# Graph attention kernel: edge lists loaded as rows, in chunks of consecutive edges

### What does this kernel compute?

```python
def _L0_gnn_ref(h, W, a_l, a_r, src, dst):      # N=2500, HEADS=4, 256 features a head
    z = jnp.einsum('ni,hif->nhf', h, W)
    el = jnp.einsum('nhf,hf->nh', z, a_l)
    er = jnp.einsum('nhf,hf->nh', z, a_r)
    e = jax.nn.leaky_relu(el[src] + er[dst], NEG_SLOPE)
    m = jax.ops.segment_max(e, dst, num_segments=N)
    ex = jnp.exp(e - m[dst])
    s = jax.ops.segment_sum(ex, dst, num_segments=N)
    alpha = ex / s[dst]
    out = jax.ops.segment_sum(alpha[:, :, None] * z[src], dst, num_segments=N)
    return out.reshape(N, HEADS * OUT_FEAT)

def _L1_gnn_ref(x, nnz_weight, bias, edge_index):
    row, col = (edge_index[0], edge_index[1])
    W = jnp.zeros((OUTDIM, INDIM), dtype=nnz_weight.dtype).at[row, col].add(nnz_weight)
    return x @ W.T + bias

edge_index = jnp.stack([src, dst])              # src, dst sorted by dst; 80000 edges
h = jnp.maximum(_layernorm(x, axis=-1), 0.0)
x = x + _L0_gnn_ref(h, W, a_l, a_r, src, dst)
h = jnp.maximum(_layernorm(x, axis=-1), 0.0)
x = x + _L1_gnn_ref(h, edge_weight, bias, edge_index)
```

### What was edited?

The windows are loaded by three indirect transfers, in which one partition gets a whole window as a row (80 rows of `dst`, 80 of `src`, 32 of `edge_weight`). They wait until the staging space of the projection's weight, which holds them, is free (`w_lo_ready`). GpSimd converts them, subtracts a slot's first node, and marks places outside the slot; TensorE transposes each block of 128 places to the partitions, and ScalarE copies the results out of PSUM. So chunk c holds 128 consecutive edges; in the ninth chunk the 128 places are permuted (`mixed`, `plain`), which deals consecutive edges over the partitions. VectorE's eight operations on the windows are dropped. In the gathers of attention GpSimd waits for `rows_used` once for three chunks, for the last of the three, where it waited for each. Declarations, semaphores and constants are left out of the diff here.

```diff
@@ -117,8 +117,9 @@
         wparts = work[:, 6240:6672].bitcast(BF16).rearrange("p (n j) -> p n j", j=3)
         wpart = [wparts[:, :, j] for j in range(3)]
 
-        win_i = work[:, 0:NSUB * C].bitcast(I32)
-        win_s = work[:, 720:1440].bitcast(I32)
+        slots = [stage_w[0:NSUB, i * WIN:(i + 1) * WIN] for i in range(7)]
+        dst_i, src_i, w_f = slots[0].bitcast(I32), slots[1].bitcast(I32), slots[2]
+        place_f, far, far2, index_f = slots[3:]
         edges_i = work[:, 1440:1440 + COLS + 1].bitcast(I32)
         edges_f = work[:, 2080:2080 + COLS + 1]
         cmp = work[:, 2720:2720 + COLS + 1]
...
@@ -426,20 +430,37 @@
...
+            last_start = pool.to_reg(E - WIN)
             pool.wait_ge(starts_ready, 1)
-            with pool.Fori(0, NSUB) as q:
-                at = pool.value_load(starts[0:1, bass.ds(q, 1)], min_val=0, max_val=E - WIN)
-                for part, what in ((win_i, dst), (win_s, src)):
-                    pool.dma_start(part[:, bass.ds(q * C, C)],
-                                   what[bass.ds(at, WIN)].rearrange("(p j) -> p j", j=C)
-                                   ).then_inc(windows_loaded, 16)
-            with pool.Fori(0, NWSUB) as q:
-                at = pool.value_load(starts[0:1, bass.ds(q, 1)], min_val=0, max_val=E - WIN)
-                pool.dma_start(wwin[:, bass.ds(q * C, C)],
-                               edge_weight[bass.ds(at, WIN)].rearrange("(p j) -> p j", j=C)
-                               ).then_inc(windows_loaded, 16)
+            pool.sem_inc(pool_turn, 1)
+            pool.wait_ge(w_lo_ready, KD)
+            pool.sem_inc(pool_turn, 1)
+            for n, to, what in ((NSUB, dst_i, dst), (NSUB, src_i, src), (NWSUB, w_f, edge_weight)):
+                pool.indirect_dma_start(to[0:n, :], None, what.rearrange("(e w) -> e w", w=1),
+                                        bass.IndirectOffsetOnAxis(ap=start_u[0:n, 0:1], axis=0),
+                                        bounds_check=last_start, oob_is_err=False).then_inc(windows_loaded, 16)
+            pool.wait_ge(windows_loaded, 48)
+            most = C * P - P
+
+            def mixed(t):
+                return t[:, most:].rearrange("q (a b c d) -> q d a c b", a=2, b=4, c=8)
+
+            def plain(t):
+                return t[:, most:].rearrange("q (d a c b) -> q d a c b", a=2, b=4, c=8)
+
+            for to, loaded in ((place_f, dst_i), (index_f, src_i)):
+                step.link(nc.gpsimd.tensor_copy(to[:, 0:most], loaded[:, 0:most]))
+                step.link(nc.gpsimd.tensor_copy(plain(to), mixed(loaded)))
+            step.link(nc.gpsimd.tensor_copy(far2[0:NWSUB, 0:P], w_f[0:NWSUB, most:]))
+            step.link(nc.gpsimd.tensor_copy(plain(w_f[0:NWSUB]), far2[0:NWSUB, 0:P].rearrange(
+                "q (a b c d) -> q d a c b", a=2, b=4, c=8)))
+            step.link(nc.gpsimd.tensor_scalar(place_f, place_f, cnt[0:NSUB, 3:4], None, ALU.subtract))
+            step.link(nc.gpsimd.tensor_scalar(far, place_f, 0.0, far_col[0:NSUB, :], ALU.is_lt, ALU.mult))
+            step.link(nc.gpsimd.tensor_scalar(far2, place_f, float(SUB - 1), far_col[0:NSUB, :], ALU.is_gt, ALU.mult))
+            step.link(nc.gpsimd.tensor_tensor(far, far, far2, ALU.add))
+            nc.gpsimd.tensor_tensor(far, far, index_f, ALU.add).then_inc(windows_placed, 1)
 
 
             def add_parts(kb, first=False):
@@ -468,8 +489,8 @@
                     if c == 0:
                         pool.wait_ge(idx_ready, q + 1)
                         pool.sem_inc(gather_turn, 1)
-                    if reuse:
-                        pool.wait_ge(rows_used, C * (q - 2) + c + 1)
+                    if reuse and c % GCH == 0:
+                        pool.wait_ge(rows_used, C * (q - 2) + c + GCH)
                         pool.sem_inc(gather_turn, 1)
                     pool.indirect_dma_start(rows[:, sl, c, :], None, zrows[:, :],
                                             bass.IndirectOffsetOnAxis(ap=idxr[:, sl, c:c + 1], axis=0),
@@ -615,7 +636,7 @@
 
             step.link(nc.vector.scalar_tensor_tensor(diff[0:1, NSUB + 2:NSUB + 3], diff[0:1, NSUB:NSUB + 1], float(WIN),
                                                      diff[0:1, NSUB + 1:NSUB + 2], ALU.is_le, ALU.mult))
-            nc.vector.tensor_scalar(starts[0:1, :], starts_f[0:1, 0:NSUB], float(E - WIN), None, ALU.min
+            nc.vector.tensor_scalar(start_u[0:NSUB, :], cnt[0:NSUB, 2:3], float(E - WIN), None, ALU.min
                                     ).then_inc(starts_ready, 1)
             v.wait_ge(starts_ready, 1)
 
@@ -647,22 +668,7 @@
             z_post(TILES - 3, 1, TILES // 2 - 1)
 
 
-            v.wait_ge(windows_loaded, 16 * (2 * NSUB + NWSUB))
-            step.link(nc.vector.tensor_copy(dloc[:, 0:NSUB * C], win_i))
-            step.link(nc.vector.tensor_tensor(dloc[:, 0:NSUB * C], dloc[:, 0:NSUB * C],
-                                              first_q[:, :, :].rearrange("p q c -> p (q c)"), ALU.subtract))
-            step.link(nc.vector.tensor_copy(srcf[:, :], win_s[:, 0:NWSUB * C]))
-            far = work[:, 1440:1440 + NSUB * C]
-            far2 = work[:, 2880:2880 + NSUB * C]
-            step.link(nc.vector.tensor_scalar(far, dloc[:, 0:NSUB * C], 0.0, float(FARSRC), ALU.is_lt, ALU.mult))
-            step.link(nc.vector.tensor_scalar(far2, dloc[:, 0:NSUB * C], float(SUB - 1), float(FARSRC),
-                                              ALU.is_gt, ALU.mult))
-            step.link(nc.vector.tensor_tensor(far, far, far2, ALU.add))
-
-            step.link(nc.vector.tensor_copy(idx[:, 0:2 * C], win_s[:, 0:2 * C]))
-            nc.vector.tensor_tensor(idx[:, 2 * C:NSUB * C], win_s[:, 2 * C:], far[:, 2 * C:], ALU.add
-                                    ).then_inc(windows_ready, 1)
-            v.wait_ge(windows_ready, 1)
+            v.wait_ge(windows_taken, 2)
             for q in range(2):
                 nc.vector.tensor_copy(idxr[:, q, :], idx[:, q * C:(q + 1) * C]).then_inc(idx_ready, 1)
 
@@ -676,6 +682,7 @@
                 step.link(nc.vector.tensor_tensor(rest, rest, part[1], ALU.subtract))
                 step.link(nc.vector.tensor_copy(part[2], rest))
 
+            v.wait_ge(windows_taken, 3)
             split_weights(wwin[:, :], wpart, wres)
             z_post(TILES - 1, 1, TILES // 2)
 
@@ -1079,12 +1086,29 @@
             z_pair(1)
             with act.Fori(2, TILES // 2 - 1) as g:
                 z_pair(g)
+            def take_windows(to, n):
+                act.wait_ge(windows_turned, n)
+                by_chunk = to[:, 0:NSUB * C].rearrange("p (q c) -> p c q", c=C)
+                nc.scalar.copy(by_chunk[:, 0:6, :], small[:, 0:6 * NSUB].rearrange("p (c q) -> p c q", c=6))
+                nc.scalar.copy(by_chunk[:, 6:C, :], turn[:, 0:3 * NSUB].rearrange("p (c q) -> p c q", c=3)
+                               ).then_inc(windows_taken, 1)
+
+            def take_weights():
+                act.wait_ge(windows_turned, 3)
+                for to, at in ((srcf, small), (wwin, turn)):
+                    ins = nc.scalar.copy(to[:, :].rearrange("p (q c) -> p c q", c=C),
+                                         at[:, 0:C * NWSUB].rearrange("p (c q) -> p c q", c=C))
+                ins.then_inc(windows_taken, 1)
+
             z_top(TILES - 4, 0, TILES // 2 - 1)
             z_hi(TILES - 2, 0)
             z_h(TILES - 1, 1)
+            take_windows(dloc, 1)
             z_top(TILES - 3, 1, TILES // 2 - 1)
             z_hi(TILES - 1, 1)
+            take_windows(idx, 2)
             z_top(TILES - 2, 0, TILES // 2)
+            take_weights()
             z_top(TILES - 1, 1, TILES // 2)
 
 
@@ -1266,9 +1290,31 @@
                 for s in range(2):
                     z_turn(2 * g + 1 + s)
                     z_product(2 * g + s, s, g + 1)
+            def chunk_of(t, n, c):
+                return t[0:n, c * P:(c + 1) * P]
+
+            def turn_windows(t):
+                for c in range(C):
+                    to = small[:, c * NSUB:(c + 1) * NSUB] if c < 6 else turn[:, (c - 6) * NSUB:(c - 5) * NSUB]
+                    ins = nc.tensor.transpose(to, chunk_of(t, NSUB, c), ident[0:NSUB, 0:NSUB])
+                ins.then_inc(windows_turned, 1)
+
+            def turn_weights():
+                pe.wait_ge(windows_taken, 2)
+                for t, at in ((index_f, small), (w_f, turn)):
+                    for c in range(C):
+                        ins = nc.tensor.transpose(at[:, c * NWSUB:(c + 1) * NWSUB], chunk_of(t, NWSUB, c),
+                                                  ident[0:NWSUB, 0:NWSUB])
+                ins.then_inc(windows_turned, 1)
+
             z_turn(TILES - 1)
+            pe.wait_ge(windows_placed, 1)
+            turn_windows(place_f)
             z_product(TILES - 2, 0, TILES // 2)
+            pe.wait_ge(windows_taken, 1)
+            turn_windows(far)
             z_product(TILES - 1, 1, TILES // 2)
+            turn_weights()
 
 
```

(25 more changed lines are left out.)

### What did one profiled run look like?

One profiled execution on the slowest core, in us unless ns is written; L12 is line 12 of the kernel. 1 busy time (PEld: TensorE's weight loads), 2 busy tenths in 40 slices (PEclk: granted clock), 3 DMA queues, 4 the chain that ended last, 5 costly groups with the idle time before them and its releaser, 6 DMA issues.

```text
span 1661.1 us, 41919 instructions
## 1 busy us (share of the span) xinstructions
PE 1089.5 (66%) x15291; PEld 767.2 (46%) x15311; DVE 1196.2 (72%) x2784; ACT 392.7 (24%) x661; POOL 963.7 (58%) x948
## 2 busy tenths in 40 slices
PE   5999994567664446476647665766566656675667
PEld 2444442233332345355535543655455545554455
DVE  7887785678888666676677766776777667766682
ACT  4232220253444111211121212121221122112211
POOL 2544430612212776776767767777777777776750
PEclk9999997888887777788878877887788878887889
DMA  6787762700000898999999999989999999998920
GB/s 212 79 106 77 91 68 32 249 1 0 0 0 2 280 333 317 341 330 337 332 334 331 321 328 344 339 314 346 332 334 343 331 334 347 319 330 313 346 91 28
DMA packets 181461, 385.87 MB, mean 232 GB/s; under 512 B 86461, under 2 KB 90557, under 8 KB 181424
## 3 DMA queue, kind: packets, MB, share of 16 engines
q0 software_dynamic: 109824, 332.70, 56.5%
q1 hardware_dynamic: 71600, 52.69, 15.2%
HBM read 413.39 MB, written 20.60 MB: 261 GB/s over the span
## 4 chain that ended last, share of the span: by engine, by line
PE 30%; DVE 19%; issue 19%; DMA 13%; POOL 10%; POOLq 5%; ACT 2%; DVEq 1%; ACTq 0%; SPq 0%
PE acc L1305 17%; DMA rows<-zrows,idxr 11%; POOL rows L474 9%; PE acc L1283 6%; PE tb L1235 6%; DVE work L741 3%; DVE er_e L746 3%; POOLq L433 3%; DVE work L777 2%; DVE work L725 1%; PE tb L1217 1%; DMA er_d<-er_t 1%; DVE work L737 1%; POOLq L439 1%; ACT hT_hi L1153 1%
## 5 line engine op out<-in xcount | busy, mean ns | idle before, releaser
L474 POOL DMA_INDIRECT rows<-zrows,idxr x720 | 807.8, 1122 | 336.1 <-issue 201.8
L1305 PE MATMUL acc<-rows,work 128*32 128x257 bf16 (+1 forms) x11520 | 459.3, 335 | 426.5 <-DVE work L777 425.3
L1305 PEld LDWEIGHTS acc<-rows,work 128*32 128x32 bf16 x11520 | 370.1, 119 | 513.8 <-DVE work L777 381.9
L1128 ACT ACTIVATE osum<-acc,rden 32x256 f32<-32x256 f32 x320 | 148.9, 465 | 460.0 <-DVE rden L788 282.0
L777 DVE TENSOR_TENSOR work<-work,prob_b 128x768 bf16<-128x768 bf16 x240 | 219.5, 967 | 4.8 <-DVE prob_b L771 0.2
L1283 PE MATMUL acc<-work 128*96 128x512 bf16 x576 | 161.0, 444 | 85.1 <-DVE work L725 66.7
L1235 PE MATMUL acc<-rows,hT_hi 128*128 128x512 bf16 x621 | 188.4, 383 | 10.4 <-DVE er_t L563 8.4
L1235 PE MATMUL tb<-w_hi,hT_hi 128*128 128x256 bf16 x640 | 175.6, 274 | 5.1 <-DVE hT_lo L840 5.1
L1235 PE MATMUL tb<-w_hi,hT_lo 128*128 128x256 bf16 x640 | 175.3, 274 | 0.0
L1235 PE MATMUL tb<-w_lo,hT_hi 128*128 128x256 bf16 x640 | 175.3, 274 | 0.0
L725 DVE TENSOR_SCALAR work<-work,srcf 128x1024 bf16<-128x1024 f16 x288 | 135.2, 525 | 34.9 <-PE acc L1283 33.9
(11 more groups left out here) (127 smaller groups left out, 1187.4 us busy)
## 6 DMA issues: line engine op xcount, KB each, us to landing
xt<-in_x SPq DMA_DIRECT2D x29, 512.0 KB
rows<-zrows,idxr POOLq DMA_INDIRECT x720
zrows<-osum SPq DMA_DIRECT2D x19, 516.0 KB
out<-yo SPq DMA_DIRECT2D x19, 512.0 KB
er_b<-er_d SPq DMA_DIRECT2D x84, 64.0 KB, 9.8
yo<-in_x SPq DMA_DIRECT2D x9, 512.0 KB
rows<-in_L_gnn_W SPq DMA_DIRECT2D x8, 512.0 KB, 8.8
work<-in_dst POOLq DMA_DIRECT2D x80, 4.5 KB
```

Of the source, the lines that this page charges most:

```text
L474: pool.indirect_dma_start(rows[:, sl, c, :], None, zrows[:, :], bass.IndirectOffsetOnAxis(ap=idxr[:, sl, c:c + 1], axis=0), bounds_check=l ...
L1128: ins = nc.scalar.activation(osum[0][SUB * s:SUB * (s + 1), h * F:(h + 1) * F], at[part, :], ACT.Copy, scale=rden[part, 2 * (s % 2) + 1:2 ...
L1305: ins = mm(at[SUB * h:SUB * (h + 1), 0:n], spread[sl][:, c, 2 * h + t, :], z[:, z0:z0 + n], start=(c == 0 and t == 0 and lo == 0), stop=(c ...
```

### How long did it take before?

| what | before |
|---|---|
| time, median of 3 runs | 1673.49 us (1662.74 to 1678.85) |
| the profiled execution, its own time / span of the trace | 1663.17 / 1661.1 us |
| busy: PE, DVE, POOL, ACT | 1089.5, 1196.2, 963.7, 392.7 us |
| POOL `rows<-zrows,idxr` (the gathers), 720 of them | 807.8 us busy, 1122 ns each, 336.1 us idle before them |
| DMA queue q0 (issued by GpSimd) | 109824 packets, 332.70 MB, 56.5% of 16 engines' span |
| chain that ended last, by engine | PE 30%, DVE 19%, issue 19%, DMA 13%, POOL 10% |

### What was predicted before the run?

The prediction took attention's transfers to bind, with GpSimd close behind. From 1673 us it took 62 us for the evened load and 8 us at the projection's end, giving 1603 us, range 1565 to 1650.

### Did it help?

New time over old: 1.0193, so slower.

The kernel after takes 1704.53 us (median of 4 runs, 1701.42 to 1709.12), against 1671.78 us for the kernel before (4 runs): the ratio is 1.0193, with a 95% interval of 1.0154 to 1.0233. It is slower by 1.9%, where 4% faster was forecast. The profiled execution took 1709.12 us.

The account below looks back on a forecast made before the run.

Parts of the forecast that it names:

- that the transfers bind: Attention: transfers set the pace at a mean DMA share of 0.93, with GpSimd close behind at 11.6 us a slot.
- the coarser wait costs little while rows queue anyway: Attention gathers: waiting once for three chunks was said to cost little because rows queue; no separate size was given.
- its other side: Attention: each slot's first issue waits for two more chunks, 1.3 us per pair of slots, about 1717 us; slower: chance 0.07.
- the other half of that rival: Attention: memory shared by all engines sets the busy share, so balance gives nothing; part of the slower case, chance 0.07.
- 62 us for the evened load: Attention: evening rows over DMA engines takes a slot from 13.6 to about 12.7 us, some 62 us over 78 slots.
- GpSimd's part: Attention: nine issues of 0.99 us and nine gaps of 0.30 us make 11.6 us a slot, close behind the transfers.
- The 8 us at the end of the projection: Projection's end: the wait for 192 small window loads goes; after added transposes and copies, about 8 us gained.

### Why was the prediction wrong?

**The main cause of the outcome is the coarser wait.** With the wait for each chunk put back into the kernel after, it took 1660.43 us, 0.9975 of the kernel before on the same chip, instead of 1.0193: all the rest of the change is worth 0.25%, where 4% were forecast. The coarser wait alone, in the kernel before, made 1.0278 of it. With the wait for each chunk put back ahead of the first three gathers of a slot alone, the kernel took 1669.43 us, so about four fifths of the cost lie there; what the other fifth is, no run shows. TensorE starts the last matmul on the first chunk of a buffer 0.55 us after its first one, and that on the third chunk after 2.05 us; the first gather into this buffer goes out 4.15 us after TensorE's start, where it was 2.24 us before.

**The step that failed: that the transfers bind, and that the coarser wait costs little while rows queue anyway.** It rested on a mean DMA share of 0.93 in attention: the DMA engines were to set the pace, and a later gather to hide behind rows that were queued already. It did not hide. The first gather of a slot came 1.91 us later, and in the slower kernel the DMA share fell to 0.89 with the same bytes: the DMA engines were not what everything waited for. A row buffer goes round a loop: nine issues (12.5 us), the wait until the last rows land (5.4), VectorE (6 and a wait of 1.1), TensorE's start, and the next first issue (2.2), 27.45 us for two slots, 13.7 us a slot. The delay sits at the head of this loop, from which the queue is filled, and it lengthened the loop by 1.73 us at that place when the wait alone was made coarser; 0.78 us of waits for VectorE and TensorE went away, the landing took 0.26 us longer, and 1.28 us were left in the sum. The prediction did name the price of a later first issue as its other side, at about 1717 us, and gave it a chance of 0.07; that memory shared by all engines sets the busy share, the other half of that rival, no run here shows.

**The term that was mis-sized most: 62 us for the evened load.** The forecast was that with the skipped places spread over the partitions the DMA engines would share the rows evenly, and that a slot would go from 13.6 to 12.7 us. The mechanism was there in part. With all else equal, the new order made the last rows land 4.34 us after the last issue, the old one 5.25 us, as it should if one engine serves the same partitions in every gather. The Trainium skill gives such a map, for a transfer of 1 MiB to 128 partitions, in DMA: Bandwidth & Descriptors, section "The descriptor swizzle"; no trace here names the engine of a packet, but the shorter landing agrees with it. In time it was worth 1667.09 against 1660.43 us, about 9 us by their ratios to the kernel before. The prediction turned the share of 0.93 into a floor for the slot and took it that the slot would go down to it. In fact other engines were next in line with hardly any slack. GpSimd's part was put at 11.6 us a slot, with 0.99 us for an issue; the mean issue took 1.122 us, and nine issues with their gaps of 0.30 us are 12.8 of 13.7 us. What GpSimd waited for beyond that was 0.92 us a slot in the kernel before, some 72 us over 78 slots, and a gain of 62 us would have had to take nearly all of it. No run here made the issues cheaper, so that they come next is read from the traces. VectorE and TensorE each have a slot of every four in which they are busy with the previous block when rows land. The earlier landing turned into 0.7 us more waiting for VectorE in one slot of four, 1.0 us for TensorE in the next, 0.7 us for GpSimd in the third.

**The 8 us at the end of the projection came to nothing, because they were spent elsewhere.** The forecast gave them for a wait of VectorE, 11.28 us long, for the window loads, and it did go. In the kernel before:

```profile
261.44 0.54 DVE L651 CAST dloc<-work 128x720 f32<-128x720 int32 x1 [11.28 <-DMA wwin<-in_edge_weight]
```

But the steps on the windows moved to GpSimd, at 44 to 62 us, where the prediction called GpSimd free and forgot who works beside it. Four small VectorE instructions of the kernel after, and GpSimd's instructions in the same time, in the timelines:

```profile
48.36 3.71 DVE L592 COPY el_all<-osum 128x4 f32<-128x4 f32 x1
...
54.48 1.50 DVE L549 SCALAR_TENSOR_TENSOR rs<-rs 128x1 f32<-128x1 f32 x1
...
56.47 2.57 DVE L550 SCALAR_TENSOR_TENSOR rs<-rs 128x1 f32<-128x1 f32 x1
59.07 2.65 DVE L549 SCALAR_TENSOR_TENSOR rs<-rs 128x1 f32<-128x1 f32 x1
```

```profile
47.86 4.18 POOL L460 TENSOR_SCALAR rows<-rows,far_col 80x1152 f32<-80x1152 f32 x1
52.14 4.18 POOL L461 TENSOR_SCALAR rows<-rows,far_col 80x1152 f32<-80x1152 f32 x1
56.40 2.62 POOL L462 TENSOR_TENSOR rows<-rows 80x1152 f32<-80x1152 f32 x1
59.10 2.60 POOL L463 TENSOR_TENSOR rows<-rows 80x1152 f32<-80x1152 f32 x1
```

In the kernel before, the copy and the first two of the others:

```profile
48.09 0.17 DVE L571 COPY el_all<-osum 128x4 f32<-128x4 f32 x1
...
50.67 0.22 DVE L528 SCALAR_TENSOR_TENSOR rs<-rs 128x1 f32<-128x1 f32 x1
50.92 0.16 DVE L529 SCALAR_TENSOR_TENSOR rs<-rs 128x1 f32<-128x1 f32 x1
```

There the four take 0.17, 0.22, 0.16 and 0.22 us; together they are 9.7 us longer in the kernel after, and three of the four end within 0.03 us of a GpSimd instruction. The rows of the second tile are sent to HBM at 68.7 us instead of 58.8 us, 9.9 us later; in all four traces with the new loading it is 68.5 to 68.9 us, in the two with the old one 58.6 and 58.8 us. At the end VectorE waits again in the kernel after, 5.37 us, until TensorE's last product is done and the edge weights behind it are transposed and copied:

```profile
271.94 0.41 DVE L679 CAST work<-wwin 128x288 bf16<-128x288 f32 x1 [5.37 <-ACT wwin L1099]
```

So the two kernels meet: the rows of the last tile are sent at 279.2 us in both. The Trainium skill, SBUF — State Buffer, section "Who interferes with whom", says that VectorE and GpSimd share a pair of ports which one of them holds for a whole instruction; the ends of these instructions agree. No run here moved the GpSimd steps elsewhere, so the 9.9 us are read from traces, not from an experiment on these steps.

### What carries over to other kernels?

A mean DMA share of 0.9 does not show that transfers bind, nor does the sum of a loop through a buffer (issue, landing, each engine, until the first issue again): its parts always add up to the measured period. The loop says where to look; change one part and measure what is left of it. Here a wait made coarser at its head, 1.73 us longer, left 1.28 us in every round and cost 2.2 to 2.8% of the time. When waits are merged, keep the fine one where the issuing engine stands idle for it: here ahead of the first three of nine gathers. And a part that gets shorter is worth what the next engine in line leaves of it, slot by slot: here the last rows landed 0.91 us earlier, and longer waits behind them took back two thirds of that. Before a gain is forecast, look at how long the engine that issues the transfers waits at all: here that was 0.92 us of a slot's 13.7 us.

### What did the hardware show that was not expected?

- VectorE instructions on 128x1 and 128x4 elements took 1.5 to 3.7 us instead of about 0.2 us beside GpSimd's instructions on 80x1152 fp32 elements of 2.6 to 4.2 us. With that work moved to an idle GpSimd, the second tile came 9.9 us later.
- A gather of 128 rows keeps GpSimd busy for 0.99 us in most cases, 1.12 us on average with some at 1.4 to 2.1 us, and a gap of 0.30 us comes before the next one, whether or not a wait is ahead of it: merging the waits left the gap at 0.30 us.
